# Fewer unread columns on TensorE in two LSTM recurrences and a GRU recurrence

## The chip, the cores and the metric

The kernel runs on one core of one Trainium2 chip. The metric is the device time of one execution in microseconds (us), given as the median of several runs. Everything is float32. In the profile the engines are PE (TensorE, matmuls), PEld (TensorE's loading of weights), DVE (VectorE), ACT (ScalarE), POOL (GpSimd) and SP (SyncE, which issues DMAs).

## The reference

A two-layer network works on `x` of 64 sequences, 32 steps and 128 features. Layer 0 adds a gated delta attention on a mixture of experts, then an LSTM followed by a routed mixture of experts. Layer 1 adds attention on the output of a GRU, then another LSTM followed by a mixture of experts. The change touches the three recurrences only. Cut to those, with `h` 64 x 128 and hidden size 128:

```python
# LSTM, 32 steps, used twice (L0_cond2, L1_cond2)
a = xw_t + prev_h @ Wh                    # 512 wide: i, f, o, g
next_c = sigmoid(f) * prev_c + sigmoid(i) * tanh(g)
next_h = sigmoid(o) * tanh(next_c)
# GRU, 32 steps, used once (L1_cond)
Z = sigmoid(xz + H @ Whz.T + bhz)
R = sigmoid(xr + H @ Whr.T + bhr)
H_tilda = tanh(xh + R * H @ Whh.T + bhh)
H_new = Z * H + (1.0 - Z) * H_tilda       # Y = H_new @ Whq.T + bhq afterwards
```

## The kernel before

Features lie on the 128 partitions. The program is one list of stages for each engine, written by hand; each engine takes its instructions in the order written, and semaphores tie the engines together. The stages follow one another: mixture of experts, delta attention, the first LSTM, the routing and its experts, the GRU, attention, the second LSTM, the last mixture of experts.

**The LSTM** (`lstm`, used with `use` 0 and 1) runs 32 steps, unrolled, on 64 columns (B = 64). A gate's sum for a pair of steps (q) lies in one PSUM bank region of 128 columns. In each step t TensorE waits for the hidden state of the step before (`s_h`), then issues `hidden` for gates F, I and G (L1616, 64 columns each), waits for the sigmoid of F (`s_sf`), and issues `hidden` for O. Then come `keep_clock` (L1621), a matmul into bank 7 that nothing reads, and `inputs` (L1611, 128 columns each, read from the residual at a stride), which prepares two of the four gates of the next pair: F and I in even steps, G and O in odd ones. The last pair (t = 30, 31) has neither. ScalarE takes the four gates (L1596 sigmoid of F, L1598 I, L1600 G, L1603 O) and the tanh of the cell (L1605). VectorE multiplies and adds (L1571, L1575, L1578) and makes the hidden state (L1584).

In the first LSTM alone, even steps from t = 2 on end with `rows_of_pair` (L1725, 136 columns, and from t = 4 on L1733, one column), which turns the pair before into rows for the routing. POOL squares a pair (L1777) and VectorE copies it (L1739).

**The GRU** (`gru`) waits in each step for the hidden state, issues `hidden` for R and Z (L2169), `keep_clock` (L2174, 256 columns, read as twice 128 ones), waits for the reset product (`s_rh`), issues `hidden` for H, the `inputs` (L2164) of the next pair (R and Z in even steps, H in odd ones), a second `keep_clock`, and in even steps up to t = 26 `unsort` (L2005), which restores a pair of steps that VectorE adds to the residual. ScalarE's sigmoid of R is L2151, its tanh L2155; VectorE's last operation of a step is L2142.

Each float32 matmul of the program is two MATMUL records in the trace. A matmul record overlaps with the next; its duration is longer than the distance to the next start.

Of the kernel before, what the change touches and what calls it, by code (L numbers as in the profile page):

```python
# [29 lines left out]
B, T, D = 64, 32, 128  # L30
N = B * T
P = 128
TILE = 512
# [58 lines left out]
def build(nc, a, out):  # L92
# [12 lines left out]
    with ExitStack() as ctx:  # L105
# [9 lines left out]
        bank = [banks[:, i * TILE:(i + 1) * TILE] for i in range(8)]  # L115
# [4 lines left out]
        residual = tok(0)  # L120


        ident = sbuf("ident", [P, P])
        ones = sbuf("ones", [P, P])
# [367 lines left out]
        def _(pool):  # L492
# [6 lines left out]
            MIX, residual, mixed, hidden=(2, 3), spread=(4, 5), weights=(6, 7), work=8,  # L499
# [1030 lines left out]
        def lstm(use, w_dram, hs, start, work_free, pair_done=None):  # L1530


            work = tok(8)
            state = tok(9)
            w_x = work[:, 0:4 * P]
            w_h = work[:, 4 * P:8 * P]
            bias = work[:, 8 * P:8 * P + 4]
            I, F, O, G = range(4)
            gc = [state[:, (2 + 2 * k) * B:(4 + 2 * k) * B] for k in range(2)]
            sig = [state[:, (6 + 3 * k) * B:(9 + 3 * k) * B] for k in range(2)]  # L1540
            prod = [state[:, (12 + 2 * k) * B:(14 + 2 * k) * B] for k in range(2)]
            tanh_c = [state[:, (16 + k) * B:(17 + k) * B] for k in range(2)]
            (s_w, s_c0, s_gf, s_gi, s_gg, s_go, s_sf, s_si, s_tg, s_so, s_pr, s_c, s_tc, s_h) = lstm_semaphores
            T0 = use * T

            def gate_pair(gate, q):

                at = 2 * B if gate == O else 0
                return bank[3 * (q % 2) + (1, 0, 0, 2)[gate]][:, at:at + 2 * B]

            def gate_of(gate, t):
                return gate_pair(gate, t // 2)[:, (t % 2) * B:(t % 2 + 1) * B]

            def hidden_of(t):
                return hs[:, t * B:(t + 1) * B]

            @stage("sync")
            def _(sp):
                sp.wait_ge(*work_free)
                sp.dma_start(work[:, 0:8 * P + 4], w_dram).then_inc(s_w, 16)  # L1560

            @stage("vector")
            def _(dve):
                for semaphore, value in start:
                    dve.wait_ge(semaphore, value)
                dve.memset(gc[0][:, B:2 * B], 0.0).then_inc(s_c0, 1)
                dve.wait_ge(s_c0, use + 1)
                for t in range(T):
                    p, u = t % 2, t + T0
                    dve.wait_ge(s_sf, u + 1)  # L1570
                    dve.tensor_tensor(prod[p][:, B:2 * B], sig[p][:, B:2 * B], gc[p][:, B:2 * B],  # L1571
                                      ALU.mult).then_inc(s_pr, 1)
                    dve.wait_ge(s_tg, u + 1)
                    dve.wait_ge(s_si, u + 1)
                    dve.tensor_tensor(prod[p][:, 0:B], sig[p][:, 0:B], gc[p][:, 0:B], ALU.mult).then_inc(s_pr, 1)  # L1575
                    dve.wait_ge(s_pr, u * 2 + 2)
                    wait(dve, s_tc, u - 1)
                    dve.tensor_tensor(gc[1 - p][:, B:2 * B], prod[p][:, 0:B], prod[p][:, B:2 * B],  # L1578
                                      ALU.add).then_inc(s_c, 1)
                    if pair_done and p == 1 and t > 1:  # L1580
                        pair_done["vector"](dve, t // 2 - 1)
                    dve.wait_ge(s_so, u + 1)
                    dve.wait_ge(s_tc, u + 1)
                    dve.tensor_tensor(hidden_of(t), sig[p][:, 2 * B:3 * B], tanh_c[p], ALU.mult).then_inc(s_h, 1)  # L1584
                if pair_done:
                    pair_done["vector"](dve, T // 2 - 1)

            @stage("scalar")
            def _(act):
                act.preload_act_table(ACT.Sigmoid)  # L1590
                act.wait_ge(s_w, use * 16 + 16)
                for t in range(T):
                    p, u = t % 2, t + T0
                    act.wait_ge(s_gf, u + 1)
                    wait(act, s_pr, u * 2 - 2)
                    act.activation(sig[p][:, B:2 * B], gate_of(F, t), ACT.Sigmoid, bias=bias[:, F:F + 1]).then_inc(s_sf, 1)  # L1596
                    act.wait_ge(s_gi, u + 1)
                    act.activation(sig[p][:, 0:B], gate_of(I, t), ACT.Sigmoid, bias=bias[:, I:I + 1]).then_inc(s_si, 1)  # L1598
                    act.wait_ge(s_gg, u + 1)
                    act.activation(gc[p][:, 0:B], gate_of(G, t), ACT.Tanh, bias=bias[:, G:G + 1]).then_inc(s_tg, 1)  # L1600
                    act.wait_ge(s_go, u + 1)
                    wait(act, s_h, u - 1)
                    act.activation(sig[p][:, 2 * B:3 * B], gate_of(O, t), ACT.Sigmoid, bias=bias[:, O:O + 1]).then_inc(s_so, 1)  # L1603
                    act.wait_ge(s_c, u + 1)
                    act.activation(tanh_c[p], gc[1 - p][:, B:2 * B], ACT.Tanh).then_inc(s_tc, 1)  # L1605

            @stage("tensor")
            def _(pe):
                def inputs(gate, q):

                    pe.matmul(gate_pair(gate, q).rearrange("p (t b) -> p t b", t=2),  # L1611
                              w_x[:, gate * P:(gate + 1) * P], pair_of_steps(residual, q), start=(gate != O), stop=False,
                              skip_group_check=True)

                def hidden(gate, t, h, ready):
                    pe.matmul(gate_of(gate, t), w_h[:, gate * P:(gate + 1) * P], h, start=False, stop=(t % 2 == 1),  # L1616
                              skip_group_check=True).then_inc(ready, 1)

                def keep_clock():

                    pe.matmul(bank[7][:, 0:TILE - 2 * B], ident[:, :], residual[:, 0:TILE - 2 * B], start=True, stop=True,  # L1621
                              skip_group_check=True)

                for semaphore, value in start:
                    pe.wait_ge(semaphore, value)
                pe.wait_ge(s_w, use * 16 + 16)
                for gate in (F, I, G, O):
                    inputs(gate, 0)
                for t in range(T):
                    q, u = t // 2, t + T0  # L1630
                    wait(pe, s_h, u)
                    h = cond[:, :] if t == 0 else hidden_of(t - 1)
                    hidden(F, t, h, s_gf)
                    hidden(I, t, h, s_gi)
                    hidden(G, t, h, s_gg)
                    pe.wait_ge(s_sf, u + 1)
                    hidden(O, t, h, s_go)
                    if q + 1 < T // 2:
                        coming = (F, I) if t % 2 == 0 else (G, O)
                        keep_clock()  # L1640
                        for gate in coming:
                            inputs(gate, q + 1)
                    if pair_done and t % 2 == 0 and t > 0:
                        pair_done["tensor"](pe, q - 1)
                if pair_done:
                    pe.wait_ge(s_h, T0 + T)
                    pair_done["tensor"](pe, T // 2 - 1)

            return s_h, T0 + T
# [447 lines left out]
        def gru(hs, y):  # L2097
# [63 lines left out]
            def _(pe):  # L2161
# [7 lines left out]
                    pe.matmul(gate_of(gate, t), w_h[:, gate * P:(gate + 1) * P], h, start=False, stop=(t % 2 == 1),  # L2169
                              skip_group_check=True).then_inc(ready, 1)  # L2170

                def keep_clock():

                    pe.matmul(bank[7][:, 0:2 * P].rearrange("p (k n) -> p k n", k=2), ident[:, :],  # L2174
                              ones[:, :].unsqueeze(1).to_broadcast([P, 2, P]), start=True, stop=True, skip_group_check=True)

                pe.wait_ge(s_yc, ROUTED)
                pe.wait_ge(s_gru_w, 16)
# [4 lines left out]
                for t in range(T):  # L2183
                    q, p = t // 2, t % 2
                    more = q + 1 < T // 2
                    wait(pe, s_h, t)
                    h = cond[:, :] if t == 0 else hidden_of(t - 1)
                    hidden(R, t, h, s_gr)
                    hidden(Z, t, h, s_gz_)
                    keep_clock()  # L2190
                    pe.wait_ge(s_rh, t + 1)
                    hidden(H, t, rh[p], s_gh)
                    if more:
                        for gate in ((R, Z) if p == 0 else (H,)):
                            inputs(gate, q + 1)
                    keep_clock()
                    if p == 0 and q + 2 < GROUPS:
                        unsort(pe, q + 2)
                pe.wait_ge(s_h, T)
# [341 lines left out]
```

## Time and profile before

| | |
|---|---|
| median of 3 runs | 1574.55 us (1574.08 to 1575.14) |
| the profiled execution | 1569.87 us, span 1568.1 us |
| busy, share of the span | PE 79%, PEld 57%, DVE 56%, ACT 44%, POOL 9% |
| mean granted TensorE clock | 0.868 |
| keep_clock, LSTMs (L1621) | 120 records, 53.4 us busy |
| keep_clock, GRU (L2174) | 128 records, 41.1 us busy |

The share of busy time is a mean over stages with different limits, so a step of a recurrence is read from a stretch of the trace. The chain of waits lists, from the end of the program back, the work that each piece waited for; "issue" in it is time that the engine spent without a wait that the profile shows. The granted clock is 1.00 at 2.4 GHz and 0.50 at 1.2 GHz.

### The profile page before, as it was taken

To read this page: it belongs to the slowest core of one execution; us is meant where nothing else is said; L and a number is where in the kernel's file an instruction comes from. 1 tells how busy PE (TensorE), PEld (TensorE's weight loads), DVE (VectorE), ACT (ScalarE), POOL (GpSimd) and SP (SyncE) were. 2 spreads that over 40 slices of the span, in tenths; PEclk is the share of its full clock that TensorE was granted. 3 is DMA by queue.
4 is the path that set the end of the run, shared out by engine and by line. 5 is a ranking of instruction groups with operands and counts; after the bars stand their busy time and mean duration, and the time that the engine had idled before them with its cause. 6 is when DMAs were issued, how large, how long until landed. Compare 5 with 4: busy or idle time off the path is not lost.

```text
span 1568.1 us, 38236 instructions
## 1 busy us (share of the span) xinstructions
PE 1244.0 (79%) x15842; PEld 900.8 (57%) x15842; DVE 873.1 (56%) x1515; ACT 682.4 (44%) x1428; POOL 144.9 (9%) x152
## 2 busy tenths in 40 slices
PE   8999645898878887247768799197997899979977
PEld 3444213676756767146666688196754666768723
DVE  2212797897866886688771333243332456433378
ACT  3444895433323331036666544253333354435445
POOL 1000000122111212300000000503001000000000
PEclk9999867888867887569889899598998899989889
DMA  1210000011111011523321210112000000000033
GB/s 55 109 48 0 8 12 1 34 36 35 49 48 49 30 43 44 141 50 86 97 78 40 99 48 1 44 43 70 3 0 6 9 14 13 16 7 1 1 139 124
DMA packets 79887, 67.99 MB, mean 43 GB/s; under 512 B 55906, under 2 KB 71266, under 8 KB 75906
## 3 DMA queue, kind: packets, MB, share of 16 engines
q1 hardware_dynamic: 78658, 63.76, 13.3%
q0 software_dynamic: 1088, 2.20, 0.5%
q8 instruction: 108, 1.77, 0.5%
q14 instruction: 33, 0.27, 0.1%
HBM read 45.92 MB, written 20.02 MB: 42 GB/s over the span
## 4 chain that ended last, share of the span: by engine, by line
PE 60%; issue 8%; DVE 7%; ACT 5%; DMA 2%; POOL 1%; ACTq 1%; SPq 0%; DVEq 0%; POOLq 0%
PE banks L794 7%; PE banks L833 5%; PE banks L768 4%; PE banks L1616 4%; PE banks L1611 4%; PE banks L2303 4%; PE banks L2333 3%; PE banks L1621 3%; ACT arena L1505 2%; PE banks L1429 2%; PE banks L2169 2%; PE banks L1411 2%; PE banks L2308 2%; PE banks L2174 2%; PE banks L2342 2%
## 5 line engine op out<-in xcount | busy, mean ns | idle before, releaser
L2370 ACT ACTIVATE arena<-banks 128x512 f32<-128x512 f32 x128 | 76.3, 597 | 119.0 <-PE banks L2333 62.9
L946 DVE SCALAR_TENSOR_TENSOR arena<-banks,qkv_weights,arena 128x496 f32<-128x496 f32 (+2 forms) x192 | 122.6, 707 | 7.6 <-ACT arena L883 7.6
L794 PEld LDWEIGHTS banks<-value_weights_by_tap,arena 128*128 128x128 f32 x1024 | 119.4, 194 | 11.0 <-issue 10.9
L794 PE MATMUL banks<-value_weights_by_tap,arena 128*128 128x128 f32 x1024 | 119.8, 277 | 0.0
L833 PE MATMUL banks<-arena 128*32 128x32 f32 x6144 | 79.7, 218 | 48.4 <-issue 39.0
L303 PE MATMUL banks<-arena 128*128 128x512 f32 x224 | 106.0, 601 | 10.6 <-DVE arena L356 7.0
L295 PE MATMUL banks<-arena 128*128 128x512 f32 x224 | 108.7, 618 | 6.9 <-DMA arena<-in_x 6.9
L833 PEld LDWEIGHTS banks<-arena 128*32 128x32 f32 x6144 | 73.0, 130 | 68.7 <-issue 54.4
L883 ACT ACTIVATE arena<-banks,qkv_weights 128x512 f32<-128x512 f32 x64 | 43.9, 687 | 121.6 <-PE banks L768 121.6
L356 DVE SCALAR_TENSOR_TENSOR arena<-banks,arena 128x512 f32<-128x512 f32 x48 | 34.0, 709 | 93.9 <-PE banks L303 79.8
L335 ACT ACTIVATE arena<-banks,arena 128x512 f32<-128x512 f32 x80 | 54.4, 688 | 64.0 <-PE banks L295 63.8
L303 PEld LDWEIGHTS banks<-arena 128*128 128x128 f32 x224 | 41.9, 191 | 68.5 <-issue 44.7
L768 PE MATMUL banks<-arena,qkv_weights 128*128 128x512 f32 x128 | 77.5, 738 | 4.5 <-DVE arena L946 4.5
L295 PEld LDWEIGHTS banks<-arena 128*128 128x128 f32 x224 | 44.1, 199 | 61.3 <-issue 53.5
L1616 PE MATMUL banks<-arena 128*128 128x64 f32 x496 | 75.3, 280 | 1.9 <-DVE arena L1584 1.9
L1012 DVE COPY_PREDICATED arena<-level_mask,banks 128x256 f32<-128x256 uint8 x80 | 39.1, 557 | 67.0 <-PE banks L833 67.0
L1616 PEld LDWEIGHTS banks<-arena 128*128 128x128 f32 x496 | 70.7, 196 | 9.1 <-DVE arena L1584 2.1
L1611 PE MATMUL banks<-arena 128*128 128x128 f32 x256 | 66.3, 394 | 5.2 <-DVE arena L1329 2.6
L1447 PE MATMUL banks<-arena 128*128 128x128 f32 x256 | 37.3, 301 | 39.7 <-DMA arena<-inverses 39.7
L1611 PEld LDWEIGHTS banks<-arena 128*128 128x128 f32 x256 | 51.6, 208 | 24.8 <-DVE arena L1329 3.4
L2303 PE MATMUL banks<-arena 128*128 128x512 f32 x128 | 60.3, 624 | 1.0 <-ACT arena L2370 1.0
L1447 PEld LDWEIGHTS banks<-arena 128*128 128x128 f32 x256 | 35.7, 218 | 41.9 <-DMA arena<-inverses 40.5
(308 smaller groups left out, 2513.3 us busy)
## 6 DMA issues: line engine op xcount, KB each, us to landing
values<-arena SPq DMA_DIRECT2D x8, 1024.0 KB, 5.4
arena<-values SPq DMA_DIRECT2D x8, 1024.0 KB, 6.1
arena<-moe_b_gate SPq DMA_DIRECT2D x8, 1024.0 KB, 4.9
arena<-in_moe_a_w SPq DMA_DIRECT2D x1, 4116.0 KB, 13.1
arena<-mix_gate SPq DMA_DIRECT2D x4, 1024.0 KB, 5.7
arena<-in_mix_w SPq DMA_DIRECT2D x5, 514.5 KB, 3.6
reads<-arena SPq DMA_DIRECT2D x8, 256.0 KB, 2.3
systems<-arena SPq DMA_DIRECT2D x32, 64.0 KB, 2.3
```

The lines of the kernel that those rows point to most:

```text
L295: pe.matmul(bank[(k * 4 * C + n * C + c) % 4][:, :], wgt[s][:, c * P:(c + 1) * P], tile_of(src, n), start=True, stop=True).then_inc(s_h, 1)
L303: mm = pe.matmul(bank[4 + n % 2][:, :], wgt[s][:, m.w2 + c * P:m.w2 + (c + 1) * P], hid[n % 2][:, c, :], start=(c == 0), stop=(c == C - 1))
L335: act.activation(dst, src_bank, hidden_act, bias=wgt[s][:, m.b1 + c:m.b1 + c + 1]).then_inc(s_a, 1)
L768: pe.matmul(bank[u % 4][:, :], qkv_w[h % 2][:, m * P:(m + 1) * P], dtile(mixed, n), start=True, stop=True).then_inc(s_pj, 1)
L794: mm = pe.matmul(v_bank(n)[:, j * P:(j + 1) * P], earlier_by[back][:, g * P:(g + 1) * P], tap_v[:, 3 - back, :], start=(back == 0), stop=( ...
L833: mm = pe.matmul(bank[6 + level % 2][T * q:T * q + T, g * T:(g + 1) * T], qk_in[h % 2][:, 1, cols], moving, start=True, stop=True, skip_gr ...
L946: dve.scalar_tensor_tensor(out=dst[:, :, back:T], in0=src[:, :, 0:T - back], scalar=tap, in1=dst[:, :, back:T], op0=ALU.mult, op1=ALU.add) ...
L1447: mm = pe.matmul(bank[n % 2][:, j * P:(j + 1) * P], inv_diag[k][:, cols], values_in[k][:, cols], start=True, stop=True, skip_group_check=True)
L1611: pe.matmul(gate_pair(gate, q).rearrange("p (t b) -> p t b", t=2), w_x[:, gate * P:(gate + 1) * P], pair_of_steps(residual, q), start=(gat ...
L1616: pe.matmul(gate_of(gate, t), w_h[:, gate * P:(gate + 1) * P], h, start=False, stop=(t % 2 == 1), skip_group_check=True).then_inc(ready, 1)
L2303: pe.matmul(out_bank[:, :], qkv_slot[k][:, (u // 4) * P:(u // 4 + 1) * P], dtile(att_in, u % 4), start=True, stop=True).then_inc(s_at, 1)
L2370: act.activation(dst, bank[u % 2][:, :], ACT.Copy).then_inc(s_ae, 1)
```

## The change

The LSTM's `keep_clock` reads four times `columns // 4` ones in place of the residual, 384 columns in the steps 0 to 5 of each use and 192 from step 6 on. In the GRU the first `keep_clock` of a step keeps 256 columns; the second is left out of even steps and has 128 columns in odd ones.

```diff
-                def keep_clock():
+                def keep_clock(columns):
 
-                    pe.matmul(bank[7][:, 0:TILE - 2 * B], ident[:, :], residual[:, 0:TILE - 2 * B], start=True, stop=True,
+                    pe.matmul(bank[7][:, 0:columns].rearrange("p (k n) -> p k n", k=4), ident[:, :],
+                              ones[:, 0:columns // 4].unsqueeze(1).to_broadcast([P, 4, columns // 4]), start=True, stop=True,
                               skip_group_check=True)
...
-                        keep_clock()
+                        keep_clock(6 * B if t < 6 else 3 * B)
...
-                def keep_clock():
+                def keep_clock(k):
 
-                    pe.matmul(bank[7][:, 0:2 * P].rearrange("p (k n) -> p k n", k=2), ident[:, :],
-                              ones[:, :].unsqueeze(1).to_broadcast([P, 2, P]), start=True, stop=True, skip_group_check=True)
+                    pe.matmul(bank[7][:, 0:k * P].rearrange("p (k n) -> p k n", k=k), ident[:, :],
+                              ones[:, :].unsqueeze(1).to_broadcast([P, k, P]), start=True, stop=True, skip_group_check=True)
...
-                    keep_clock()
+                    keep_clock(2)
                     pe.wait_ge(s_rh, t + 1)
                     hidden(H, t, rh[p], s_gh)
                     if more:
                         for gate in ((R, Z) if p == 0 else (H,)):
                             inputs(gate, q + 1)
-                    keep_clock()
+                    if p == 1:
+                        keep_clock(1)
```

Order of TensorE in the first LSTM, steps 5 and 6, before. A row with x4 is the four gates of a step, one with x2 the inputs of two gates.

```order
L1616 MATMUL banks<-arena 128x64 x4
L1621 MATMUL banks<-arena,ident 128x384
L1611 MATMUL banks<-arena 128x128 x2
L1616 MATMUL banks<-arena 128x64 x4
L1621 MATMUL banks<-arena,ident 128x384
L1611 MATMUL banks<-arena 128x128 x2
L1725 MATMUL banks<-arena 128x136
L1733 MATMUL banks<-ones,arena 128x1
```

The same steps in the changed kernel, whose lines after the first `keep_clock` are one higher:

```order
L1616 MATMUL banks<-arena 128x64 x4
L1621 MATMUL banks<-ones,ident 128x384
L1611 MATMUL banks<-arena 128x128 x2
L1616 MATMUL banks<-arena 128x64 x4
L1621 MATMUL banks<-ones,ident 128x192
L1611 MATMUL banks<-arena 128x128 x2
L1726 MATMUL banks<-arena 128x136
L1734 MATMUL banks<-ones,arena 128x1
```

Nothing changed place; the unread matmul of the second of these steps has half the columns.

Order of TensorE in the GRU's steps 0 and 1, before (L2005 is `unsort`):

```order
L2169 MATMUL banks<-cond,arena 128x64 x2
L2174 MATMUL banks<-ones,ident 128x256
L2169 MATMUL banks<-arena 128x64
L2164 MATMUL banks<-arena 128x128 x2
L2174 MATMUL banks<-ones,ident 128x256
L2005 MATMUL banks<-arena 128x128
L2169 MATMUL banks<-arena 128x64 x2
L2174 MATMUL banks<-ones,ident 128x256
L2169 MATMUL banks<-arena 128x64
L2164 MATMUL banks<-arena 128x128
L2174 MATMUL banks<-ones,ident 128x256
```

And in the changed kernel:

```order
L2170 MATMUL banks<-cond,arena 128x64 x2
L2175 MATMUL banks<-ones,ident 128x256
L2170 MATMUL banks<-arena 128x64
L2165 MATMUL banks<-arena 128x128 x2
L2006 MATMUL banks<-arena 128x128
L2170 MATMUL banks<-arena 128x64 x2
L2175 MATMUL banks<-ones,ident 128x256
L2170 MATMUL banks<-arena 128x64
L2165 MATMUL banks<-arena 128x128
L2175 MATMUL banks<-ones,ident 128x128
```

One unread matmul has gone from the even step, where the inputs are now followed by `unsort`; that of the odd step has 128 columns. The order on the other engines is the same as before.

## Rows read from the trace of the kernel before

**Rows 1.** The page: span, and the granted clock over 40 slices.

```profile
span 1568.1 us, 38236 instructions
...
PEclk9999867888867887569889899598998899989889
```

**Rows 2.** Busy time by stretch: first LSTM, GRU, second LSTM, a thin attention stretch.

```profile
905.00:976.00 71.00, 71.00 (x405) 60.60 (x406) 25.34 (x114) 33.70 (x128) 4.79 (x12) 1.00 0.04 11
1089.00:1163.00 74.00, 73.14 (x383) 55.19 (x381) 29.74 (x150) 22.99 (x81) 5.38 (x6) 1.00 0.03 7
1406.00:1474.00 68.00, 68.00 (x370) 57.16 (x370) 23.79 (x106) 35.39 (x134) 0.00 (x0) 1.00 0.00 1
756.00:797.00 41.00, 30.07 (x190) 24.35 (x191) 30.11 (x64) 25.48 (x72) 0.25 (x1) 0.92 0.28 69
```

Its columns are the stretch, its length, busy time (and count) of PE, PEld, DVE, ACT and POOL, the granted clock, the DMA share and GB/s.

**Rows 3.** Chain of waits, second LSTM, one step: start, us, what.

```profile
1430.63 0.87 PE banks L1611 x4
1431.50 1.01 PE banks L1616 x8
1432.51 0.70 PE banks L1621 x2
```

**Rows 4.** Timeline, end of the second LSTM: start, length, engine, line, operation.

```profile
1474.06 0.49 PE L1621 MATMUL banks<-arena,ident 128*128 128x384 f32 x1
...
1474.38 1.04 PE L1611 MATMUL banks<-arena 128*128 128x128 f32 x4
...
1474.72 0.23 DVE L1584 TENSOR_TENSOR arena<-arena 128x64 f32<-128x64 f32 x1 [0.39 <-ACT arena L1605]
...
1475.63 0.31 ACT L1596 ACTIVATE arena<-banks,arena 128x64 f32<-128x64 f32 x1 [1.02 <-PE banks L1616]
...
1477.30 0.22 DVE L1584 TENSOR_TENSOR arena<-arena 128x64 f32<-128x64 f32 x1 [0.39 <-ACT arena L1605]
...
1478.06 0.31 ACT L1596 ACTIVATE arena<-banks,arena 128x64 f32<-128x64 f32 x1 [0.85 <-PE banks L1616]
```

**Rows 5.** Chain of waits, first LSTM, an even step and the odd step's start.

```profile
928.50 0.87 PE banks L1611 x4
929.37 0.23 PE banks L1725 x2
929.60 0.12 PE banks L1733 x2
929.72 1.12 PE banks L1616 x8
930.83 0.70 PE banks L1621 x2
```

**Rows 6.** Timeline, GRU: sigmoids of R in three steps, weight loads of the second.

```profile
1101.22 0.31 ACT L2151 ACTIVATE arena<-banks,arena 128x64 f32<-128x64 f32 x1 [1.42 <-PE banks L2169]
...
1103.27 0.52 PEld L2169 LDWEIGHTS banks<-arena 128*128 128x128 f32 x4 [0.42 <-DVE arena L2142]
...
1103.75 0.31 ACT L2151 ACTIVATE arena<-banks,arena 128x64 f32<-128x64 f32 x1 [1.05 <-PE banks L2169]
...
1106.65 0.31 ACT L2151 ACTIVATE arena<-banks,arena 128x64 f32<-128x64 f32 x1 [1.42 <-PE banks L2169]
```

**Rows 7.** Chain of waits, GRU, from the inputs of an even step on.

```profile
1104.88 0.91 PE banks L2164 x4
1105.79 0.43 PE banks L2174 x2
1106.23 0.22 PE banks L2005 x2
```

**Rows 8.** Chain of waits, the second LSTM's first step.

```profile
1396.01 1.60 PE banks L1616 x8
1397.61 1.39 PE banks L1621 x2
1399.00 0.85 PE banks L1611 x4
```

**Rows 9.** Busy time by stretch: the second LSTM's first steps.

```profile
1396.00:1401.00 5.00, 5.00 (x22) 4.39 (x21) 1.13 (x5) 2.14 (x7) 0.00 (x0) 0.50 0.02 7
```

## The prediction

> **What bounds the three recurrences now.** I read the page first [rows 1]: the span is 1568.1 us and the granted clock is below 0.9 in much of it. Then busy time by stretch [rows 2]. In both LSTMs PE is busy in 71.00 of 71.00 and 68.00 of 68.00 us, in the GRU in 73.14 of 74.00, all at clock 1.00, while ACT and DVE are busy half the time or less. Overlapping records could make a waiting PE look full, so the chain of waits decides. In the second LSTM it is made of PE alone, step after step [rows 3]: inputs 0.87, hidden 1.01, unread columns 0.70 us, together 2.58 us per step. Every step that has unread columns is set by the length of TensorE's list.
>
> What would set a step if that list were shorter is seen at the end of the same LSTM [rows 4]. Step 30 has no unread columns and no inputs: the sigmoid of F starts at 1475.63 in step 30 and at 1478.06 in step 31, so the chain of gates, cell and hidden state takes 2.43 us with PE idle before it. The hidden state tells the same: with a full list the sigmoid starts 0.68 us after it is done (1474.95 to 1475.63), without one 0.54 us (1477.52 to 1478.06). I take 2.42 us as the floor of an LSTM step.
>
> In the first LSTM an even step also carries the rows for the routing. The chain [rows 5] is 0.87 + 0.23 + 0.12 + 1.12 + 0.70 = 3.04 us, all PE; an odd step is 2.58.
>
> The GRU alternates as well [rows 6]: 2.53 us from the odd to the even step (1101.22 to 1103.75), 2.90 us from the even to the odd (1103.75 to 1106.65). The chain of the even step ends in inputs 0.91, unread columns 0.43 and restoring 0.22 us [rows 7], without a gap. Before the even step's hidden matmuls the weight loads stood idle for 0.42 us until DVE had made the hidden state [rows 6]: after an odd step PE already waits. So 2.53 us is the floor of a GRU step and odd steps stand on it.
>
> **The change part by part.** A record of 384 columns starts at 1474.06 and the next matmul at 1474.38 [rows 4]: 0.32 us, or 0.83 ns a column. Each unread matmul is two records [rows 3], so 192 columns fewer are 2 x 0.16 = 0.32 us off TensorE's list.
>
> - Second LSTM, steps 6 to 29 (24 steps): the list falls from 2.58 to 2.26 us, under the floor. A step goes to 2.42: 24 x 0.16 = 3.9 us. Half of what is removed only becomes idle time.
> - First LSTM, odd steps 7 to 29 (12): the same, 12 x 0.16 = 1.9 us.
> - First LSTM, even steps 6 to 28 (12): 3.04 - 0.32 = 2.72, still above the floor, so all of it counts: 12 x 0.32 = 3.8 us.
> - GRU, even steps 2 to 26 (13): without the second unread matmul the list is 2.90 - 0.43 = 2.47 us, under the floor of 2.53: 13 x 0.37 = 4.8 us. Late next is the hidden state. Restoring moves up 0.43 us; its reader on DVE comes in the odd step and is not hurried by it.
> - GRU, even step 28, without restoring (0.22): 2.68 to 2.53, 0.15 us.
> - GRU, step 0: at the start of a recurrence the clock is at its lower level (0.50 in the like place of the second LSTM [rows 9]), and two records of 384 columns cost 1.39 us there [rows 8]. By columns, 256 cost 0.93 us. The gain lies between 0.37 (the full-clock step) and 0.93; I take 0.6, since part of it meets the floor.
> - GRU, odd steps: 128 columns fewer in a list that already waits: nothing. The cover is the wait for the hidden state. First matmul of each GRU step: unchanged. Steps 0 to 5 of the LSTMs: as many columns, read as four times 96 ones; nothing, if that reading is as fast.
> - No DMA, semaphore or wait is added, and the queues of SP, POOL, ACT and DVE are as before. The routing's rows stand behind the unread matmul and come earlier. POOL's squares and the gathers for restoring are long done where TensorE asks for them, and a list shorter by 0.3 us in 5 does not reach them.
>
> Sum: 3.9 + 1.9 + 3.8 + 4.8 + 0.15 + 0.6 = 15.2 us. The profiled execution took 1569.87 us (span 1568.1), so it would take 1554.7. The median of the runs lies 4.7 us above that execution; I take the saving off the median: 1574.55 - 15.2 = 1559.3 us. A difference of 0.2%, 3.1 us, is about what a measurement of this kernel can tell from no change.
>
> The row of 0.32 us for 384 columns sets the price. The Trainium skill (TensorE: Matmul & The Clock Gate, Back-to-back issue gap) gives a warm matmul N / 2.4 + 2.5 ns, half of that per column; this case's rows disagree, with float32 in two records of 0.32 us each. By the page's price 0.16 us would come off a list, the even steps of the first LSTM would give 1.9 and not 3.8 us, and the sum would be 13.3.
>
> **Rivals.**
>
> *The clock falls inside the recurrences* (this is the one that ends slower). The unread columns keep TensorE working; with fewer, the granted clock may leave 1.00 during a recurrence. The place is steps 6 to 29 of the LSTMs and all of the GRU, some 190 us after the change. The price: at the lower level a full LSTM step is 1.60 + 1.39 + 0.85 = 3.84 us [rows 8], with half the unread columns 3.84 - 0.70 = 3.14, against 2.42: each us at half clock costs 0.23 us. The saving is gone after 15.2 / 0.23 = 66 us at half clock. With half of the 190 us there it costs 22 us, and the time is 1581. With 10 to 60 us at half clock it is 1561 to 1573; take 1567. Against it: after the change PE is still at work in about 2.26 of 2.42 us of the second LSTM's step, and a thinner stretch, with PE busy 30.07 of 41.00 us, holds a clock of 0.92 [rows 2]. For it: that stretch is not at 1.00, and nothing in the trace shows the LSTM with fewer columns. I give 0.07 to the slow end and 0.07 to the partial one. The Trainium skill speaks against the change here (same page, A second HAM failure mode: psum-queue depth-cycling): frequent short idles between groups of matmuls made the clock of a kernel swing. The GRU has such short idles after its odd steps, at clock 1.00 [rows 2, 6], so as far as this trace reaches it does not agree.
>
> *Reading ones four times is slow, so the LSTM's edit doesn't do what it says.* A strided reading costs: the inputs take 0.87 us for four records of 128 columns [rows 3], 1.70 ns a column. At that price 192 columns cost 0.33 us, no less than 384 now, so the LSTMs gain nothing, and their first six steps with 384 columns lose 0.66 us each, 12 x 0.66 = 7.9. With the GRU's 5.6 gained, the time is 1576.9, within 0.2% of before. Against it: the GRU already reads ones twice, and 256 columns in two records cost 0.43 us [rows 7], 0.84 ns a column. Chance 0.03.
>
> *The floor is higher than 2.42 with inputs in the list.* In steps 30 and 31 nothing stood before the hidden matmuls; with inputs still running until 0.1 us before the hidden state, half of the 0.16 us could stay. Then 36 steps give 0.08 us less each, 2.9 us in all, and the time is 1562.2. Chance 0.12.
>
> **How the numbers follow.** The forecast gets 0.71, with 1556.5 to 1562 as its own range: the recurrences move earlier against the clock's changes, so the number of steps at half clock at the start of the GRU and of the second LSTM, and in the later stages, can move by one or two either way, at 0.7 us (3.14 - 2.42) to 1.3 us (3.84 - 2.58) each. The price of the page and the higher floor lie above, inside 1563. The range takes in part of the case with a few us at half clock: 1556 to 1566. Left out are the slow end, the slow reading and the worse half of the partial case, about 0.15. Faster by over 0.2%: 0.71 + 0.12 + 0.07 less a little, 0.89. Within 0.2%: 0.04 (slow reading, and the edge of the partial case). Slower: 0.07.
>
> **What would show it right or wrong.** The distance between sigmoids of F should be 2.42 us in the second LSTM from step 6 on, 2.72 and 2.42 in turn in the first, and 2.53 in all steps of the GRU. The chain of waits in the second LSTM should pass through ACT and DVE, no more through PE alone. Two records of 192 columns should add about 0.38 us to a list in place of 0.70. The granted clock should stay 1.00 from the third step of each recurrence to its end. A clock of 0.50 in any of the stretches, a record of 192 columns whose successor starts over 0.2 us later, or a GRU step above 2.6 us would make the prediction wrong.

## The result and the profile after

The changed kernel takes 1549.12 us (median of 4 runs, 1546.64 to 1552.32), against 1574.85 before beside it: a ratio of 0.9837, 95% interval 0.9815 to 0.9858. It was measured twice more with the experiments, and gave 0.9874 (0.9856 to 0.9891) and 0.986 (0.9838 to 0.9883). So it is 20 to 26 us faster. The forecast was 15.2 us faster, with a range that ended at 1556; the time lies 7 us below that end.

The profiled execution took 1550.52 us. The page of after, span and clock [rows 1]:

```profile
span 1548.8 us, 38172 instructions
...
PEclk9999866888878887658899899688998999989889
```

There are 64 instructions fewer in the trace: the sixteen unread matmuls of the GRU's even steps are 32 MATMUL records and 32 weight loads. That number became important.

The chain of waits of after in the second LSTM [rows 3], two steps:

```profile
1405.03 0.87 PE banks L1611 x4
1405.90 1.17 PE banks L1616 x8
1407.07 0.38 PE banks L1621 x2
1407.45 0.87 PE banks L1611 x4
1408.32 1.17 PE banks L1616 x8
1409.49 0.38 PE banks L1621 x2
```

The unread columns cost 0.38 us in place of 0.70, the step 0.87 + 1.17 + 0.38 = 2.42 in place of 2.58. The hidden matmuls' piece grew from 1.01 to 1.17 us. In the timeline of after its weight loads now wait for VectorE's hidden state, which they did not before:

```profile
1408.21 1.14 PEld L1616 LDWEIGHTS banks<-arena 128*128 128x128 f32 x8 [0.30 <-DVE arena L1584]
```

The same view in the first LSTM [rows 5]:

```profile
928.98 0.88 PE banks L1611 x4
929.85 0.23 PE banks L1726 x2
930.08 0.12 PE banks L1734 x2
930.20 1.11 PE banks L1616 x8
931.31 0.38 PE banks L1621 x2
```

An even step is 0.88 + 0.23 + 0.12 + 1.11 + 0.38 = 2.72, as forecast, with no wait in it (1.11, as before). The GRU's sigmoids of R in the timeline of after [rows 6]:

```profile
1100.86 0.32 ACT L2152 ACTIVATE arena<-banks,arena 128x64 f32<-128x64 f32 x1 [1.05 <-PE banks L2170]
...
1103.39 0.31 ACT L2152 ACTIVATE arena<-banks,arena 128x64 f32<-128x64 f32 x1 [1.05 <-PE banks L2170]
...
1105.92 0.31 ACT L2152 ACTIVATE arena<-banks,arena 128x64 f32<-128x64 f32 x1 [1.05 <-PE banks L2170]
```

Apart from the first (3.01) and two of 2.60 us near the start, all steps are 2.53 us. Busy time by stretch of after, the three recurrences [rows 2]:

```profile
905.00:974.00 69.00, 69.00 (x426) 61.07 (x425) 27.02 (x121) 35.15 (x132) 5.56 (x14) 1.00 0.07 22
1085.00:1154.00 69.00, 65.06 (x356) 50.49 (x354) 29.51 (x149) 23.02 (x82) 5.35 (x6) 1.00 0.03 7
1389.00:1455.00 66.00, 66.00 (x381) 54.69 (x379) 24.32 (x108) 36.03 (x137) 0.00 (x0) 1.00 0.00 1
```

The clock is 1.00 in all three stretches. The steps are what was forecast. To see where the rest came from, both traces are cut at the first and last sigmoid of F and R. These two executions lie 19.3 us apart, less than the medians (25.7):

| stretch, us | before | after | |
|---|---|---|---|
| up to the first LSTM | 892.8 | 894.9 | +2.1 |
| first LSTM | 87.2 | 81.5 | -5.7 |
| to the GRU | 101.4 | 101.0 | -0.4 |
| GRU | 84.4 | 79.0 | -5.4 |
| attention (last sigmoid of R to first of F) | 230.6 | 223.5 | -7.1 |
| second LSTM | 81.6 | 77.1 | -4.5 |
| last experts | 90.1 | 91.7 | +1.6 |

The attention stage, in which nothing was edited, gave more than any recurrence. That was in no part of the prediction. The second LSTM's 4.5 us are 3.9 from its steps 6 to 29 and 0.6 from its first two steps, which take 3.66 and 2.58 us in place of 3.79 and 3.09.

### The profile page after: what moved, and what is told of

The parts are those of the page before. It is cut to its first block, busy times and chain, and to the rows that moved or that the text cites. A ratio compares the mean times of both kernels' runs of the same rounds, so it can differ in the third digit from the quotient of the medians.

```text
span 1548.8 us, 38172 instructions
## 1 busy us (share of the span) xinstructions
PE 1224.9 (79%) x15810; PEld 889.2 (57%) x15810; DVE 874.5 (56%) x1515; ACT 681.4 (44%) x1428; POOL 144.8 (9%) x152
## 3 DMA queue, kind: packets, MB, share of 16 engines
q8 instruction: 108, 1.77, 0.5%
## 4 chain that ended last, share of the span: by engine, by line
PE 59%; issue 8%; DVE 8%; ACT 6%; DMA 2%; POOL 1%; ACTq 1%; SPq 0%; DVEq 0%; POOLq 0%
PE banks L794 8%; PE banks L833 5%; PE banks L1616 5%; PE banks L768 4%; PE banks L1611 4%; PE banks L2305 4%; PE banks L2335 3%; PE banks L2170 2%; PE banks L1411 2%; PE banks L1429 2%; ACT arena L1505 2%; PE banks L2310 2%; PE banks L1621 2%; PE banks L2344 2%; PE banks L303 2%
## 5 line engine op out<-in xcount | busy, mean ns | idle before, releaser
L303 PE MATMUL banks<-arena 128*128 128x512 f32 x224 | 106.9, 605 | 10.5 <-DVE arena L356 6.8
L356 DVE SCALAR_TENSOR_TENSOR arena<-banks,arena 128x512 f32<-128x512 f32 x48 | 34.0, 708 | 95.3 <-PE banks L303 81.5
L303 PEld LDWEIGHTS banks<-arena 128*128 128x128 f32 x224 | 42.2, 192 | 69.0 <-issue 45.2
L295 PEld LDWEIGHTS banks<-arena 128*128 128x128 f32 x224 | 44.3, 200 | 61.6 <-issue 53.8
L1616 PEld LDWEIGHTS banks<-arena 128*128 128x128 f32 x496 | 66.2, 193 | 19.0 <-DVE arena L1584 12.9
L1447 PEld LDWEIGHTS banks<-arena 128*128 128x128 f32 x256 | 36.0, 219 | 42.1 <-DMA arena<-inverses 40.6
L1066 POOL TENSOR_TENSOR arena<-arena 128x1024 f32<-128x1024 f32 x16 | 41.9, 2617 | 194.3 <-PE banks L833 194.3
```

The lines of the kernel that those rows point to most:

```text
L295: pe.matmul(bank[(k * 4 * C + n * C + c) % 4][:, :], wgt[s][:, c * P:(c + 1) * P], tile_of(src, n), start=True, stop=True).then_inc(s_h, 1)
L303: mm = pe.matmul(bank[4 + n % 2][:, :], wgt[s][:, m.w2 + c * P:m.w2 + (c + 1) * P], hid[n % 2][:, c, :], start=(c == 0), stop=(c == C - 1))
L1447: mm = pe.matmul(bank[n % 2][:, j * P:(j + 1) * P], inv_diag[k][:, cols], values_in[k][:, cols], start=True, stop=True, skip_group_check=True)
```

## The experiments

The runs fall into five groups (e, f, h, i, k). Every ratio is to the kernel before, measured beside its group on the same chip; its median there was 1571.0, 1572.1, 1574.8, 1577.6 and 1573.6 us. "Attention" is the length of that stretch in the kernel's one trace.

| run | ratio, 95% interval | attention, us |
|---|---|---|
| e1_lstm_a | 0.9959 (0.9941 to 0.9977) | 229.1 |
| e2_lstm_b | 0.998 (0.9963 to 0.9996) | 229.6 |
| e3_gru | 0.9919 (0.9894 to 0.9944) | 225.1 |
| e4_all | 0.9874 (0.9856 to 0.9891) | 221.3 |
| f1_late_half | 0.9865 (0.9844 to 0.9887) | 225.4 |
| f2_late_whole | 0.9899 (0.9877 to 0.9921) | 225.2 |
| f3_before_late_half | 1.0025 (1.0008 to 1.0041) | 233.2 |
| f4_early_constants | 0.9831 (0.9807 to 0.9856) | 217.5 |
| h1_gru_first_half | 0.9938 (0.9916 to 0.996) | 222.5 |
| h2_gru_last_half | 0.9937 (0.9915 to 0.9958) | 226.0 |
| h3_no_unread_lstm | 1.0059 (1.0038 to 1.0079) | 227.1 |
| h4_first_lstm_even_none | 0.9852 (0.9833 to 0.9872) | 221.3 |
| i1_gru_nine | 0.9947 (0.9933 to 0.9961) | 223.4 |
| i2_gru_two | 0.9987 (0.9971 to 1.0002) | 228.0 |
| i3_best | 0.9784 (0.9767 to 0.9801) | 218.2 |
| i4_all_again | 0.986 (0.9838 to 0.9883) | 225.6 |
| k1_pad_sixteen | 0.9903 (0.9886 to 0.992) | 231.6 |
| k2_before_odd_out | 0.9962 (0.9944 to 0.998) | 226.5 |

### One recurrence at a time

```diff
+                        keep_clock(3 * B if use == 0 and t >= 6 else 6 * B)      (e1; use == 1 in e2)
```

> Only the first LSTM's unread columns are halved from step 6 on. The steps themselves: 2.72 and 2.42 us in turn in place of 3.04 and 2.58, 5.7 us off the stage. Theory C (the ten us beyond the recurrences are a matter of when later stages meet the clock's changes): the rest of the kernel moves by anything from -7 to +7 us, mostly in the attention stage. Theory R (they belong to the recurrences' own edits, one of them): here 5.7 us in all, or that edit is this one and it is 12 or more.

> Only the second LSTM's unread columns are halved from step 6 on. Steps of 2.42 in place of 2.58 us, 3.9 us off the stage. Nothing before it is touched, so the attention stage has no reason to change: theory C gives 3.9 plus or minus 3 (one expert stage behind it), theory R 3.9.

> Only the GRU's unread matmuls are thinned. Even steps 2.53 in place of 2.90 us, 5.4 us off the stage. Theory G (the attention behind the GRU gains since it starts in another place against the clock): 10 to 14 us in all, half of it in the attention stage. Theory R: 5.4.

> The changed kernel again, for its spread. Steps as in the trace of after (2.42, 2.72, 2.53). Theory C: times spread over some 5 us, with the attention stage between 221 and 229 us in the profiled execution. A fixed gain behind the recurrences would give 1549 and an attention stage of 221 us again.

By their ratios e1 is 6.4 us faster (1571.0 x 0.0041) where its steps give 5.7, and e2 3.1 where they give 3.9: within their intervals, each edit of an LSTM is its steps. e3, with the GRU's part of the diff, is 12.7 us faster where its steps give 5.4. The extra belongs to the GRU's edit. Theory C, chance in where later stages meet the clock, would have scattered over all four.

### A later start of the attention

My next theory (P) was the place of the attention against the clock's changes. One more memset on POOL delays its start:

```diff
             pool.wait_ge(s_gru, GRU)
+            pool.memset(probs_diag[:, 0:8, :, :], 0.0).then_inc(s_late, 1)
+            pool.wait_ge(s_late, 1)
```

> The changed kernel with one more memset of 2048 columns (1.75 us) on POOL between the GRU and the attention, so that the attention starts 1.75 us later. Theory P (the attention stage is faster after the GRU's edit because it starts at another distance from the clock's changes): the later start puts it back near the distance of before, and the kernel loses 1.75 plus some 6 us, about 7.5 us more than the changed kernel, with 38 us or more of the stage at half clock. Theory D (the stage is faster for another reason, or by chance): it loses 1.75 us.

> The same with 4096 columns (3.5 us). Theory P: the distance is nearly that of the changed kernel again, so it loses its own 3.5 us and keeps some 27 us at half clock, and is faster than the kernel with 1.75 us. Theory D: it loses 3.5 us and is 1.75 us slower than the kernel with half of it.

> The kernel before with the same 1.75 us of waiting. Theory P: the attention starts where the changed kernel's does, so waiting longer makes the kernel faster, by some 6 - 1.75 = 4 us, with about 27 us at half clock in place of 40. Theory D: 1.75 us slower.

The theory fell. f1 should have lost 7.5 us and stands at 0.9865, no slower than the changed kernel (0.9874, in another group). f2 should have been faster than f1 and is slower, 0.9899. f3 should have been faster than before and is slower, 1.0025. The attention stage stayed in its group: 225.4 and 225.2 us with the edit, 233.2 without, their delays of 1.75 and 3.5 us included.

### Which part of the GRU, and how much

Four kernels with both LSTMs as before and the GRU's edit in a part of its even steps; the diff is against the GRU of after:

```diff
-                    if p == 1:
+                    if p == 1 or not (t < 14):        (h1; t >= 14 in h2; 10 <= t < 28 in i1; t in (24, 26) in i2)
-                        keep_clock(1)
+                        keep_clock(2)
```

> The kernel before, with the second unread matmul left out in the GRU's even steps 0 to 12 alone (all others keep 256 columns). The GRU itself is 2.8 us shorter. Theory L (the attention gains because the GRU's end falls elsewhere): some gain or loss behind the GRU that is the same as in the run with the last steps, since both GRUs end at the same distance. Theory Q (it gains because the thin unread work reaches to the GRU's end): the attention stage stays at 229 to 231 us and the kernel gains 2.8. Theory N (nothing but the steps): 2.8.

> The same for even steps 14 to 28. The GRU is 2.8 us shorter. Theory L: as in the run with the first steps. Theory Q: the attention stage is at 221 to 225 us, the kernel gains 8 or more. Theory N: 2.8.

> The kernel before with the second unread matmul left out in nine even steps of the GRU, 10 to 26: the GRU is 9 x 0.378 = 3.4 us shorter. Theory L (what matters behind the GRU is where its end lies against the clock's changes): by the distances in the traces so far this length puts the GRU's end where it was before, so the attention stage is at 229 to 231 us with 38 to 43 us at half clock again, and the kernel gains 3.4. Theory S (any shorter GRU gains some 6 us behind it): the kernel gains some 10 us, the attention stage is at 222 to 226.

> The same for two even steps, 24 and 26: the GRU is 0.76 us shorter. Theory L: the end is moved by 0.76 us, less than in any run that gained, so the attention stage lies between the two groups, the kernel gains 1 to 5 us. Theory S: 6 to 8 us.

h1 and h2 gain 9.8 and 9.9 us, where their GRUs are 2.7 and 2.4 us shorter. (The edit of h2 also reaches step 30, so it takes out nine matmuls, h1 seven.) So the place inside the GRU does not matter (against Q). i1, whose GRU I had made so long that its end would fall where it fell before, gains 8.4 us and not 3.4 (against L). i2 gains 2.1 us, its interval reaching to none, and not the 6 to 8 of theory S. The extra goes with the number of matmuls taken out: about 1 us for two, 5 to 7.5 for seven, nine and sixteen, each with an interval of 2 to 4 us either way. What these runs share is not a time but a count.

### The code of the attention moved

The view of one line shows it: the attention's matmuls that mix the values (`mix_values`, L2333 before, L2335 after), and what PE's loads and matmuls waited for ahead of them (the two are added up). Before:

```profile
L2333 PE MATMUL banks<-arena x512: 272/273/477, 1222.3 to 1387.5; 128*64 128x128 f32 x171
its engine sat idle before it (us, times) until:
  DVE arena L2434: 13.1, 2
  issue: 10.6, 8
```

After:

```profile
L2335 PE MATMUL banks<-arena x512: 269/273/476, 1211.9 to 1371.3; 128*64 128x128 f32 x171
its engine sat idle before it (us, times) until:
  DVE arena L2436: 13.1, 2
  issue: 1.2, 5
```

"issue" has no releaser. Of the 10.6 us before, 4.8 are PE's own. The timeline of PE in the kernel before, at two of these places (L2320 are the small matmuls of the logits):

```profile
1220.46 1.87 PE L2320 MATMUL banks<-arena 64*32 64x32 f32 x122 [1.49 <-issue]
1222.26 1.11 PE L2333 MATMUL banks<-arena 128*64 128x128 f32 x4
1224.27 5.80 PE L2333 MATMUL banks<-arena 128*64 128x128 f32 x60 [0.89 <-issue]
...
1248.79 0.47 PE L2333 MATMUL banks<-arena 128*64 128x128 f32 x1
1251.05 6.20 PE L2333 MATMUL banks<-arena 128*64 128x128 f32 x61 [1.78 <-issue]
```

and in the kernel after, in the same two heads:

```profile
1210.86 0.97 PE L2322 MATMUL banks<-arena 64*32 64x32 f32 x90 [2.25 <-issue]
1211.89 4.97 PE L2335 MATMUL banks<-arena 128*64 128x128 f32 x64
...
1234.90 1.00 PE L2322 MATMUL banks<-arena 64*32 64x32 f32 x94 [1.99 <-issue]
1235.92 2.56 PE L2335 MATMUL banks<-arena 128*64 128x128 f32 x32
1238.71 2.57 PE L2335 MATMUL banks<-arena 128*64 128x128 f32 x32 [0.22 <-issue]
```

Before, PE stops twice per head: inside the logits, and again 122 + 4 or 126 + 1 matmuls later, inside the mixing. After, the first stop falls later in the logits, with 90 or 94 small matmuls still to come, and the second is gone (first head) or down to 0.22 us (second head, 94 + 32 = 126 matmuls later). From 1218 to 1232 us the only DMA in the trace of before is this (queue: packets, MB, share):

```profile
q8 instruction: 2, 0.03, 0.9%
```

So PE waits for blocks of its own instructions, 16384 bytes each. The DMA records of the trace give the times. Around the first of these heads three such blocks move, from 1217.86 (just ahead of that window), 1221.63 and 1226.38 us on, in 0.9 to 1.4 us each; PE goes on 1.2 us after the first has landed (1220.46) and 1.5 us after the second (1224.27). At the third it does not stop. The Trainium skill (Runtime: NRT & Kernel Launch, Instruction fetch mechanics) describes blocks of 16 KiB, 256 instructions, that are fetched ahead, with a cost that is mostly hidden. The block's size agrees with the packets, and the 126 or 127 matmuls between two stops, with as many weight loads, are 252 to 254 instructions. That the cost is hidden does not hold here, where stops of 0.9 to 3.1 us stand in the profile of before.

From the first matmul behind one border to the first behind the next it is 3.81 us (1220.46 to 1224.27) and 3.78 us (1247.27 to 1251.05) before, and 3.81 us (1234.90 to 1238.71) after. So in these three a block did not follow the last sooner than that, and PE stops if it is through with one earlier. 122 logits and 4 mixing matmuls are over in 2.9 us, which leaves a stop of 0.89; 94 logits and 32 mixing matmuls take 3.6, which leaves 0.22. Taking instructions out of the program ahead moves the borders towards the mixing, whose matmuls are the longer ones: after, the first stop stands 32 matmuls later (90 left of the logits in place of 122, 94 in place of 126), and these are, with their weight loads, the 64 instructions by which the program is shorter.

The stops are seen in the first passes of the code (the heads at about 35, 53, 80 and 195 us behind the GRU). In the later passes of the loop between them, from 1257 to 1358 us, no block moves in the trace of before, and they take 21.7 us a head in every trace.

The other traces agree. "PE idle" is what the groups of instructions book on "issue" ahead of the mixing matmuls:

| matmuls fewer ahead of the attention | kernels | PE idle, us |
|---|---|---|
| none | before, e1, e2, f3 | 4.8, 4.1, 3.8, 4.8 |
| two | i2 | 3.7 |
| seven | h1 | 1.1 |
| nine | i1, h2 | 0.8, at most 0.2 |
| sixteen | after, e3, e4, f1, f2, f4, i4 | at most 0.5 in each |
| 28 and 40 | h4, i3, h3 | at most 0.2 in each |

Two runs put this (theory F) to the test. k1 puts sixteen matmuls of one column back, where PE waits for POOL in any case; k2 takes sixteen out of the kernel before where they cost nothing:

```diff
+            for _ in range(16):                      (k1, before the attention's first wait)
+                pe.matmul(bank[7][:, 0:1], ident[:, :], ones[:, 0:1], start=True, stop=True, skip_group_check=True)
...
-                    keep_clock()                     (k2, the second one of a step)
+                    if p == 0:
+                        keep_clock()
```

> The changed kernel with sixteen matmuls of one column that nothing reads, in the 6.1 us in which PE waits for POOL at the start of the attention. TensorE's program behind the GRU lies where it lay in the kernel before; GRU and LSTMs keep their short steps. Theory F (the attention gains because sixteen matmuls fewer ahead of it shift its code against the blocks in which TensorE's instructions arrive): the gaps inside the first mixing matmuls of the attention (1.3, 2.3 and 2.4 us in the kernel before, none in the changed one) come back, the stage is at 228 to 231 us, the kernel is 5 to 7 us slower than the changed one, ratio 0.990 to 0.991. Theory S (a shorter GRU gains it by the clock): no gap comes back, ratio 0.986.

> The kernel before without the second unread matmul in the GRU's sixteen odd steps, where PE waits for the hidden state anyway; the even steps keep theirs. The GRU stays at 84.4 us. Theory F: sixteen matmuls fewer, so the gaps inside the mixing matmuls go and the kernel is 5 to 7 us faster, attention stage 221 to 226 us, though no step of a recurrence is shorter. Theory S: no difference.

k1: the GRU and the first LSTM are as short as in the changed kernel (78.9 and 81.5 us), but the ratio is 0.9903 (0.9886 to 0.992), the attention stage 231.6 us, the line of the mixing has 10.9 us of "issue" (PE's own 5.1), and the stops are back at the same counts:

```profile
1213.39 1.48 PE L2322 MATMUL banks<-arena 64*32 64x32 f32 x122 [1.38 <-issue]
1214.80 1.11 PE L2335 MATMUL banks<-arena 128*64 128x128 f32 x4
1216.92 6.08 PE L2335 MATMUL banks<-arena 128*64 128x128 f32 x60 [1.00 <-issue]
```

Its gain is 1573.6 x 0.0097 = 15.3 us, near the sum that the prediction gave for the recurrences; the interval reaches from 12.6 to 17.9. k2: the GRU takes 84.6 us (84.4 before) and no step of a recurrence is shorter, yet the kernel is 6.0 us faster (0.9944 to 0.998, so 2.8 to 8.8 us), the stage 226.5 us, "issue" ahead of the mixing 0.3 us, and the mixing matmuls follow the logits without a stop:

```profile
1219.93 1.49 PE L2321 MATMUL banks<-arena 64*32 64x32 f32 x90 [2.25 <-issue]
1221.35 6.98 PE L2334 MATMUL banks<-arena 128*64 128x128 f32 x64
```

Theory F held both times, with both stages at or just past the edge of what it gave (231.6 for 228 to 231, 226.5 for 221 to 226). Against the changed kernel k1 is 4.6 to 6.8 us slower by the repeated ratios, which stand in other groups. One thing speaks for caution: in the traces of k1 and k2 the second LSTM begins with four steps of 3.80 to 3.85 us at half clock, where the traces of before and after have one or two slow ones. f3 has four as well and i4, the changed kernel again, three, so this is no mark of the padding, but part of k1's loss may lie there. In k2 it works against the gain.

The stops alone are not the whole gain. Those inside the mixing were 1.3, 2.3 and 2.4 us between starts before, but the ones in the logits grew (1.6 to 2.4 in one head): PE's "issue" idle in logits and mixing together falls from 12.2 to 9.0 us. The rest goes with the clock. The stage has 42.7 us at half clock before and 27.3 after, 38.5 in k2 and 45.3 in k1. Over the 18 traces in which POOL makes the constants after the GRU, the length of the stage (less the delays of f1 to f3) follows 1.0 us for each us of "issue" and 0.34 us for each us at half clock, to within 1.7 us: an estimate, fitted to these traces. By it the 7.1 us between before and after are 3.1 of stops and 5.2 of clock, 1.2 too many. The time at half clock is not fixed by the program: the changed kernel itself had 27.3, 25.0 and 35.4 us in its three traces. With no matmul taken out it was 38.4 to 45.3, with seven or more 24.8 to 38.5. That the stops bring on half clock is likely by this, and not shown by itself.

### What holds the clock

The rival that was to end slower was tried by leaving out all unread columns of the LSTMs from step 6 on:

```diff
-                        keep_clock(6 * B if t < 6 else 3 * B)
+                        if t < 6:
+                            keep_clock(6 * B)
```

> The changed kernel without any unread columns in the LSTMs from step 6 on. If the clock holds at 1.00, the second LSTM stays at its floor of 2.42 and the first one's even steps fall from 2.72 to 2.42, 3.6 us faster than the changed kernel. If the clock falls, as my rival feared, a step at half clock is about 1.60 + 0.85 = 2.45 us of matmuls and more with the wait for the sigmoid, some 2.9 us: up to 48 x 0.5 = 24 us slower. I expect the fall, for part of the steps, in the second LSTM above all.

1.0059: slower than before. Busy time by stretch of this run, both LSTMs:

```profile
925.00:988.00 63.00, 61.48 (x272) 58.52 (x271) 19.73 (x89) 29.59 (x98) 3.98 (x10) 0.50 0.00 1
1408.00:1486.00 78.00, 73.71 (x318) 65.03 (x317) 23.87 (x106) 39.02 (x133) 0.00 (x0) 0.58 0.00 1
```

Steps 6 to 9 (6 to 8 in the second LSTM) take 2.42 us; then the clock falls and never comes back inside the recurrence, and a step takes 3.08 us, 3.44 with the rows for the routing. 0.66 us of 3.08 is 0.21 us per us at half clock; the prediction's price was 0.23, for steps that still have 192 unread columns. The two LSTMs take 28 us more than in the trace of after.

Less can be taken out where other work stands in the list:

```diff
+                        if not (use == 0 and t >= 6 and t % 2 == 0):
+                            keep_clock(6 * B if t < 6 else 3 * B)
```

> The changed kernel without unread columns in the first LSTM's even steps from 6 on, where the rows for the routing stand in the list; odd steps keep 192. The list of an even step falls from 2.72 by 0.38 to under the floor: 12 x 0.30 = 3.6 us faster than the changed kernel, with the clock at 1.00. If the clock falls, steps of 2.9 us and more show up and the gain is lost.

The first LSTM falls from 81.5 to 78.0 us with all steps from 6 on at 2.42 and the clock at 1.00, as expected. The ratio of 0.9852 beside 0.9874 of e4 (another group) cannot show 3.6 us by itself.

### The attention's constants earlier, and the best version

At the start of the attention PE waits 6.1 us for POOL's memset and mask. f4 makes POOL wait for the routed experts and its own gathers instead of the GRU:

```diff
-            pool.wait_ge(s_gru, GRU)
+            pool.wait_ge(s_yc, ROUTED)
+            pool.wait_ge(s_own[0], 16 * GROUPS // 2)
+            pool.wait_ge(s_own[1], 16 * GROUPS // 2)
```

> The changed kernel with POOL's memset and mask of the attention made during the GRU, so that the 6.1 us in which PE waits for POOL at the start of the attention go. By the wait alone 6 us faster than the changed kernel. Theory P adds or takes up to 7 us, by where the attention then starts, and the clock no longer falls in that wait.

0.9831, some 7 us faster than by e4's ratio, which stands in another group; the stage takes 217.5 us. But the memset met a step of the GRU. The timeline of f4:

```profile
1097.24 3.51 POOL L2265 MEMSET arena<- 128x4096 f32 x1 [1.74 <-DMA arena<-moe_a_out,arena]
1098.65 2.15 DVE L2136 TENSOR_SCALAR arena<-arena 128x64 f32<-128x64 f32 x1
1098.75 2.05 DVE L2012 TENSOR_TENSOR arena<-arena,banks 128x128 f32<-128x128 f32 x1
...
1101.53 0.66 PE L2170 MATMUL banks<-arena 128*128 128x64 f32 x4 [1.77 <-DVE arena L2143]
```

A VectorE operation of 0.19 us takes 2.15 us and ends as POOL's memset does (1100.80 and 1100.75), the step is 1.5 us longer, PE idle for 1.77 us, and then the clock falls to 0.50 for 10 us. The GRU takes 83.0 us in place of 79.0. i3 splits the memset into sixteen and adds h4's edit:

> The changed kernel, with no unread columns in the first LSTM's even steps from 6 on (3.6 us less by its steps) and the attention's constants made by POOL during the GRU, in sixteen memsets of 256 columns so that none holds up a step of the GRU for long. 6.1 us of PE's wait at the start of the attention go, less 0.8 in which the half clock there is shorter or longer. 9 us faster than the changed kernel if the clock holds through the GRU; if a step is still held up and the clock falls there, some 4 us of it are lost.

> The changed kernel once more, beside the run above and for the spread: 0.987 of before, the attention stage at 221 to 226 us.

i3 is the fastest: 1543.46 us against 1556.28 of the changed kernel (i4) and 1577.59 of the kernel before beside them. Its GRU takes 78.9 us, its first LSTM 78.0, and the attention's first projection starts 7 us earlier after the GRU (13.2 us from the last sigmoid of R to its first weight load, against 20.3 in after). It gains 12.8 us on i4 where 9 were expected; what the other 4 are is open.

## Why the prediction was wrong

- **What bounds a step, and the floors: right.** 2.42, 2.72 and 2.53 us came out to 0.01 us.
- **The sum of the recurrences: right.** 15.2 us forecast; 5.7 + 5.4 in the traces of the first LSTM and the GRU, 3.9 from the steps 6 to 29 of the second. In k1, where the rest is undone, it is 15.3 us by ratio, give or take 2.7.
- **The price of columns: the row was right.** 0.32 us for two records with half the columns; by the price of the Trainium skill (TensorE: Matmul & The Clock Gate, Back-to-back issue gap), as the prediction worked it out, an even step of the first LSTM would have been 2.88 and not 2.72.
- **GRU, step 0:** 3.53 to 3.01 us, 0.52 where 0.6 was taken.
- **"No DMA, semaphore or wait is added, and the queues ... are as before": here the prediction failed.** The sentence is true, and what hung on it is not: that nothing changes outside the three recurrences but a few steps at half clock. The attention stage stood in the sum at nothing, and it gave 7.1 us in the traces. The part costed what each removed matmul does and not that its instructions are gone. Sixteen matmuls fewer moved the attention's code against the blocks in which it arrives, and three stops of PE went. The rows were there: 4.8 us of "issue" ahead of the mixing matmuls in the groups of instructions, beside a queue of instructions on the profile's page, and I passed them by, since nothing in that stage was edited. k2 shows it by itself (6.0 us), k1 the other way (4.6 to 6.8).
- **The range: too narrow below.** It allowed 3 us for all that is not a step. With the 5 to 7 us the repeated measurements (20 and 22 us faster) are accounted for. The first comparison gave 25.7; what is left of it, some 4 us, was not seen again. It rests on four executions before and four after, of a kernel whose executions lay 8 to 12 us apart in each later group. I leave that part open.
- **The clock: the rival did not come, but its place was right.** With 192 columns the clock stays; without them it falls. The price of 0.23 us per us was near (0.21 in h3). The stretch from step 6 on in the LSTMs, with all of the GRU, is 200 us and not 190. "1.00 from the third step on" held in the traces of before and after, not in those of i4 and k1, where the second LSTM's third step is still at half clock.
- **Reading ones four times** costs nothing: 0.38 us for 2 x 192 columns, and the second LSTM's steps with 384 stay at 2.58. **A higher floor** did not show.
- **The view that should have changed** did not in the way I said: the chain of the second LSTM still passes through PE alone, with the wait inside the hidden matmuls' piece. It shows in the timeline instead, as 0.30 us ahead of their weight loads.

## What to carry to other kernels

Read the floor of a recurrence from a step in which the suspected bound is absent, then cap each saving with it: half of what this change took from the second LSTM only became idle time. When a change alters the number of instructions of an engine, ask for that engine's "issue" idle in every later stage with short instructions, edited or not, and test it by padding with instructions that cost nothing. Work kept for the clock can be thinned where other work stands beside it, but its full removal can cost more than the work did.

## What the runs showed of the hardware that was not expected

- TensorE stops 0.9 to 3.1 us for blocks of its own instructions where 256 short matmuls run in a row, on the first pass of a piece of code; 126 matmuls and their weight loads did not pass in less than 3.5 to 3.9 us there (3.78 to 3.86 before, 3.53 to 3.87 in k1). A loop's later passes run without (21.7 us per head in all traces).
- Beside a POOL memset of 3.51 us a VectorE operation of 0.19 us took 2.15 us. In the thinned GRU, 1.77 us of idle PE stood ahead of 10 us at half clock.
- At the start of the attention the clock fell and rose at the same distances behind the GRU's end (10.3 to 10.5 and 20.6 to 20.8 us) in before, e1, e2 and f3, though that end came up to 8 us earlier or later in the execution. i1 has them at 10.5 and 20.7 us too, and its stage takes 223.4 us and not 229 to 231: the distance did not decide the attention's time.
